# Moving the small SBUF tensors of a graph-convolution kernel behind the large ones

## The chip, the cores and the metric

One Trainium2 chip, all 8 cores. Each core runs the same program on its own 16 of the 128 graphs, and nothing is exchanged between cores. The metric is the device time in microseconds (us) of the slowest core. TensorE is the matmul engine, VectorE (DVE in the profile), ScalarE (ACT) and GpSimd (POOL) do the elementwise work, and SyncE (SP) issues every DMA.

## The reference, cut to what matters

For each graph, with node features x (128 nodes by 512) and an adjacency matrix adj (128 by 128):

```python
def hypergraph_conv(x, adj, W, b):
    H = (adj != 0); w = adj[0]                    # w: first row, one weight per hyperedge
    xw = x @ W.T
    Dn = 1 / (H @ w)      (0 where H @ w <= 0)
    Be = 1 / H.sum(axis=0)
    return Dn[:, None] * (H @ (Be[:, None] * (H.T @ xw))) + b

h = layer_norm(relu(hypergraph_conv(x, adj, W1, b1)), gamma, beta)     # 512 -> 1024
y = hypergraph_conv(h, adj, W2, b2)                                   # 1024 -> 512
out = layernorm(x + (y + x))
```

Everything is float32.

## The kernel before, in words

**Tiling.** The 16 graphs of a core are 4 batches of 4 graphs. D H B H^T depends on the adjacency alone, so it is built once per graph as one 128 by 128 operator G, whose transpose lies in `gt`. A batch goes through these steps:

1. *Operator.* VectorE makes the 0/1 matrix and its row scales (`edge_scales`), TensorE multiplies (`operator`, L305, reading `ht_sb` and `beht_w`), VectorE and ScalarE scale the product into `g_sb` (L677, L521), TensorE transposes (L313), ScalarE copies to `gt` (L530). `gth` (L538) and `gtl` (L700) are the rounded part and the rest of `gt`.
2. *Aggregation of x.* `aggregate_x`, L327: `x_ring` times `gt` in float32, 128 columns each, into `p_at`. ScalarE writes the rounded part `ath` (L542), VectorE the rest `atl` (L695).
3. *First projection.* `hidden`, L335, L336, L340: three products of 512 columns for each of 8 tiles and 4 input tiles (rounded by rounded, rest by rounded, rounded by rest). ScalarE applies bias and relu twice (`rh` L561, `rr` L566) and squares (`rq` L570). VectorE makes the rest `rl` (L896) and adds up `sums` (L749 to L761) for the layer norm.
4. *Second projection.* `project`, L463 to L465: again three products, now with `rh` and `rl` as weights and `w2h`, `w2l` moving. The layer norm is applied behind it: `centred` (L809, which reads the constant row `cbb`) and `ys` (L819, which reads `wbb`).
5. *Aggregation of y.* `yh` (ScalarE L630) and `yl` (VectorE L841) are multiplied by `gth` and `gtl` (L420 to L423), then the residual `resid` (L743, from x and `b2b`) is added (L850), statistics are taken (L856), and the last layer norm (GpSimd L995, L998; ScalarE L574) leaves the result in `t_sb`, which is stored.

The first batch also prepares the weights: `w1h`/`w1l` from stages that lie in `t_sb` and `resid`, `w2h`/`w2l` from stages in `x_sb1` and `t_sb`, and the rows `cbb` and `wbb`, which are sums over W2 with gamma and beta (`add_gamma` L710 and L714 into `centred`, `add_beta` L720 and L724 into `wbb`, `split_sum` L730). Every product's second operand in the code, `pe.matmul(out, weights, moving)`, is loaded as weights, and the third streams through.

**Order.** The order of every engine's instructions is written out by hand in one block per engine. All synchronisation is by semaphores. All DMAs go through SP's queue, in this order at the start: adjacency, half of x, first half of W1's first quarter, the other halves of both, W1's second quarter, the vectors, W1's third and fourth, W2's first half (into `x_sb1`), adjacency of batch 1; then, behind waits, W2's second half and b2.

**Addresses.** SBUF tensors are laid out in the order in which they are declared, each rounded up to 32 bytes, from 16512 bytes into each partition (which is a multiple of 64) to 224288. Nothing in the program but the address depends on the place of a declaration. In the kernel before, counting the remainder of each start address:

| tensors | start, modulo 64 | modulo 256 | modulo 512 |
|---|---|---|---|
| `w1h`, `w1l`, `w2h`, `w2l`, `ident`, `ones`, `ones_r` | 0 | 128 | 128 |
| `b2b`, `wbb`, `cbb` (behind `vectors_sb`, 96 bytes) | 32 | 224 | 224 |
| `adjt_sb`, `x_sb0`, `x_sb1`, `ht_sb` | 0 | 0 | 256 |
| `g_sb`, `gt`, `gth`, `gtl` (behind `beht_w`, 2064 bytes) | 32 | 32 | 288 |
| `ath`, `atl`, `rr`, `rh`, `rl`, `rq`, `sums` | 0 | 0 | 0 |
| `fold` (behind `own_sums`) | 32 | 32 | 288 |
| `centred`, `ys`, `yh`, `yl`, `resid`, `t_sb` | 0 | 64 | 320 |

Single tiles of these tensors are 512, 1024 or 2048 bytes apart, so a tile has its tensor's remainder. The exception is `beht_w`: its four graphs lie 516 bytes apart.

Of the kernel before, what the change touches and what calls it, by code (L numbers as in the profile page):

```python
# [12 lines left out]
P = 128  # L13
CORES = 8

GB = 4
# [9 lines left out]
def adj_resnorm_kernel(nc, x, adjt, w1t, vectors, w2t, b2, out):  # L26
# [10 lines left out]
    HT = DH // P  # L37
# [7 lines left out]
    BLOCKS = P // BLOCK  # L45
# [5 lines left out]
    with ExitStack() as ctx:  # L51
        def sb(name, shape, dt=F32):
            return ctx.enter_context(nc.sbuf_tensor(name, shape, dt))
# [13 lines left out]
        ident = sb("ident", [P, P])  # L67
        ones = sb("ones", [P, P])
        ones_r = sb("ones_r", [P, P], F32R)
        vectors_sb = sb("vectors_sb", [P, 3, HT])  # L70
        b1c, gammac, betac = (vectors_sb[:, i] for i in range(3))
        b2b = sb("b2b", [P, DI])

        wbb = sb("wbb", [P, DI])
        cbb = sb("cbb", [P, DI])
        neghalf = sb("neghalf", [P, GB])

        adjt_sb = sb("adjt_sb", [P, GB, P])
        x_ring = [sb(f"x_sb{i}", [P, DT, GB, P]) for i in range(2)]


        ht_sb = sb("ht_sb", [P, GB, P])
        beht_w = sb("beht_w", [P, GB, P + 1])
        g_sb = sb("g_sb", [P, GB, P])
        gt = sb("gt", [P, GB, P])
        gth = sb("gth", [P, GB, P], F32R)
        gtl = sb("gtl", [P, GB, P], F32R)
        small = sb("small", [P, 14, GB])


        ath = sb("ath", [P, DT, COLS], F32R)
# [7 lines left out]
        rq = sb("rq", [P, RS, COLS])  # L99
        sums = sb("sums", [P, 2, COLS])  # L100

        block_sums = sb("block_sums", [P, 2, GB * BLOCKS])
        row_sums = sb("row_sums", [P, 2, GB])
        own_sums = sb("own_sums", [P, 2 * GB, BLOCKS])
        fold = sb("fold", [P, P])
        own_block = sb("own_block", [P, BLOCKS])

        centred = sb("centred", [P, 2, DI])
        ys = sb("ys", [P, 2, DI])
# [1 line left out]
        yl = sb("yl", [P, 2, DI], F32R)  # L111
        resid = sb("resid", [P, GB, DI])
        t_sb = sb("t_sb", [P, GB, DI])
        STATS = 6
        bns = sb("bns", [P, GB, 2 * STATS])
        mean_var2 = sb("mean_var2", [P, GB, 2])
# [521 lines left out]
        def _(dve):  # L638
# [214 lines left out]
            def piece_statistics(piece):  # L853
                part = slice(0, STATS) if piece.cols.start == 0 else slice(STATS, 2 * STATS)
                dve.wait_ge(t_ready, piece.n + 1)
                dve.bn_stats(bns[:, piece.g, part], t_sb[:, piece.g, piece.cols]).then_inc(bns_ready, 1)  # L856

            def graph_statistics(piece):
                parts = STATS if piece.cols.start == 0 else 2 * STATS
                dve.wait_ge(bns_ready, piece.n + 1)  # L860
                dve.bn_aggr(mean_var2[:, piece.g], bns[:, piece.g, :parts]).then_inc(mean_var2_ready, 1)
# [155 lines left out]
def build_program(shapes):  # L1017
    nc = bass.Bass("TRN2", target_bir_lowering=False)
    ins = [nc.dram_tensor(name, shapes[name], F32, kind="ExternalInput").ap() for name in _INS]
    batches, tiles, _, graphs, _ = shapes["x"]  # L1020
    out = nc.dram_tensor("out", (batches, P, graphs, tiles * P), F32, kind="ExternalOutput").ap()
    adj_resnorm_kernel(nc, *ins, out)
    return nc
# [31 lines left out]
```

## Time and profile before

| | us |
|---|---|
| runs of the kernel before | 239.29, 239.41, 260.9 |
| their median | 239.41 |
| the profiled execution, own time | 238.95 |
| its span, slowest core (core 5) | 237.4 |
| spans of the eight cores | 235.5 to 237.4 |
| time outside the span | 1.6 |

The span is the time from a core's first instruction to its last; the own time also holds what lies around it. All rows below are of one execution, so sums are made against its 238.95 us.

### The profile page before, as it was taken

How to read it: one execution, taken by the hardware profiler on the slowest of the kernel's cores; microseconds unless marked ns; L12 is line 12 of the kernel's file. 1: busy time of each engine (PE TensorE's matmuls, PEld its weight loads, DVE VectorE, ACT ScalarE, POOL GpSimd, SP SyncE). 2: the span in 40 equal slices, each digit the busy share in tenths (PEclk: the TensorE clock that was granted, in tenths of full speed). 3: DMA queues.
4: the chain of work that ended last, by engine and by line, in shares of the span. 5: the costliest groups of instructions: out<-in, count | busy, mean ns of one | idle time of the engine just before them, and what ended most of it. 6: DMA issues, size and time to landing. Idle time of an engine off the chain costs nothing.

```text
span 237.3 us, 3828 instructions; the slowest of 8 cores (235.5 to 237.4 us)
## 1 busy us (share of the span) xinstructions
PE 221.2 (93%) x1065; PEld 182.6 (77%) x1065; DVE 181.5 (76%) x374; ACT 111.5 (47%) x189; POOL 25.2 (11%) x42
## 2 busy tenths in 40 slices
PE   7799899599898999999999999999999999999980
PEld 6686688488687888888888888888888888888770
DVE  3487999998989689984875489966876479657782
ACT  2476989511323688621222778620232886601121
POOL 1000000001102320001021130001022230001022
PEclk9999999889999999999999999999999999999996
DMA  5999210500000002700600004000000004000012
GB/s 106 291 270 303 55 44 0 180 0 1 0 3 0 0 1 99 302 0 0 177 4 0 0 3 178 0 1 3 0 0 0 4 0 178 0 3 0 0 71 107
DMA packets 6180, 14.15 MB, mean 60 GB/s; under 512 B 528, under 2 KB 528, under 8 KB 5776
## 3 DMA queue, kind: packets, MB, share of 16 engines
q1 hardware_dynamic: 6160, 13.91, 18.5%
q8 instruction: 9, 0.15, 0.2%
q14 instruction: 11, 0.09, 0.1%
HBM read 9.71 MB, written 4.19 MB: 59 GB/s over the span
## 4 chain that ended last, share of the span: by engine, by line
PE 61%; DVE 16%; issue 9%; DMA 6%; ACT 3%; SPq 2%; DVEq 1%; POOLq 0%; POOL 0%; ACTq 0%
PE p_main L336 9%; PE p_main L335 9%; PE p_main L340 9%; DMA x_sb<-w2t 6%; PE p_main L463 6%; PE p_main L465 6%; PE p_main L464 6%; PE p_at L327 3%; DVE w2l L704 2%; DVE ys L819 2%; PE p_stat L464 2%; PE p_stat L465 2%; PE p_stat L463 2%; DVE rl L896 1%; DVE sums L752 1%
## 5 line engine op out<-in xcount | busy, mean ns | idle before, releaser
L335 PE MATMUL p_main<-ath,w1h 128*128 128x512 f32 x128 | 51.1, 399 | 1.5 <-ACT rr L566 1.5
L336 PE MATMUL p_main<-ath,w1l 128*128 128x512 f32 x128 | 50.5, 395 | 0.0
L340 PE MATMUL p_main<-atl,w1h 128*128 128x512 f32 x128 | 49.9, 395 | 0.0
L463 PE MATMUL p_main<-w2h,rh 128*128 128x512 f32 x96 | 39.6, 413 | 0.0
L464 PE MATMUL p_main<-w2l,rh 128*128 128x512 f32 x96 | 38.5, 401 | 0.0
L465 PE MATMUL p_main<-w2h,rl 128*128 128x512 f32 x96 | 38.5, 401 | 0.0
L896 DVE TENSOR_TENSOR rl<-rr,rh 128x512 fp32r<-128x512 f32 x32 | 22.0, 687 | 11.4 <-ACT rr L566 11.0
L335 PEld LDWEIGHTS p_main<-ath,w1h 128*128 128x128 f32 x128 | 24.1, 188 | 7.4 <-issue 1.9
L630 ACT ACTIVATE yh<-ys 128x512 fp32r<-128x512 f32 x15 | 9.5, 632 | 40.7 <-DVE ys L819 40.7
L340 PEld LDWEIGHTS p_main<-atl,w1h 128*128 128x128 f32 x128 | 24.1, 188 | 5.7
L336 PEld LDWEIGHTS p_main<-ath,w1l 128*128 128x128 f32 x128 | 24.1, 188 | 5.4
L561 ACT ACTIVATE rh<-p_main,vectors_sb 128x512 fp32r<-128x512 f32 x32 | 21.8, 680 | 10.6 <-PE p_main L340 10.5
L542 ACT ACTIVATE ath<-p_at 128x512 fp32r<-128x512 f32 x16 | 9.5, 595 | 28.5 <-PE p_at L327 28.5
L465 PEld LDWEIGHTS p_main<-w2h,rl 128*128 128x128 f32 x96 | 18.5, 192 | 4.4
L566 ACT ACTIVATE rr<-p_main,vectors_sb 128x512 f32<-128x512 f32 x32 | 21.7, 679 | 0.0
L570 ACT ACTIVATE rq<-rr 128x512 f32<-128x512 f32 x32 | 20.3, 633 | 2.9
L463 PEld LDWEIGHTS p_main<-w2h,rh 128*128 128x128 f32 x96 | 18.5, 192 | 3.9 <-issue 0.2
L464 PEld LDWEIGHTS p_main<-w2l,rh 128*128 128x128 f32 x96 | 18.5, 192 | 3.8
L995 POOL TENSOR_TENSOR small<-small,neghalf 128x1 f32<-128x1 f32 x16 | 12.1, 755 | 84.3 <-DVE small L865 84.3
L574 ACT ACTIVATE t_sb<-t_sb,small 128x512 f32<-128x512 f32 x15 | 12.2, 810 | 15.6 <-POOL small L998 15.6
L327 PEld LDWEIGHTS p_at<-gt,x_sb 128*128 128x128 f32 x128 | 16.4, 191 | 2.7 <-issue 1.5
L327 PE MATMUL p_at<-gt,x_sb 128*128 128x128 f32 x128 | 16.8, 276 | 1.1 <-DVE atl L695 1.1
(125 smaller groups left out, 338.3 us busy)
## 6 DMA issues: line engine op xcount, KB each, us to landing
x_sb<-x SPq DMA_DIRECT2D x3, 1024.0 KB, 6.3
out<-t_sb SPq DMA_DIRECT2D x3, 1024.0 KB, 4.3
adjt_sb<-adjt SPq DMA_DIRECT2D x4, 256.0 KB, 4.5
x_sb<-x SPq DMA_DIRECT2D x2, 512.0 KB, 7.0
resid<-w1t SPq DMA_DIRECT2D x2, 512.0 KB, 10.8
x_sb<-w2t SPq DMA_DIRECT2D x1, 1024.0 KB, 14.8
t_sb<-w2t SPq DMA_DIRECT2D x1, 1024.0 KB, 9.6
out<-t_sb SPq DMA_DIRECT2D x4, 256.0 KB, 2.5
```

The lines of the kernel that those rows point to most:

```text
L327: last = pe.matmul(p_at[dt % 2][:, g * P:(g + 1) * P], x_ring[b % 2][:, dt, g], gt[:, g], start=True, stop=True)
L335: pe.matmul(p_main[ht % MAIN][:], w1h[:, dt, cols], ath[:, dt], start=dt == 0, stop=False)
L336: pe.matmul(p_main[ht % MAIN][:], w1l[:, dt, cols], ath[:, dt], start=False, stop=False)
L340: last = pe.matmul(p_main[ht % MAIN][:], w1h[:, dt, cols], atl[:, dt], start=False, stop=dt == DT - 1)
L463: pe.matmul(acc, rh[:, ht, rows], w2h[:, ht, piece.cols], start=ht == 0, stop=False)
L464: pe.matmul(acc, rh[:, ht, rows], w2l[:, ht, piece.cols], start=False, stop=False)
L465: last = pe.matmul(acc, rl[:, ht, rows], w2h[:, ht, piece.cols], start=False, stop=ht == HT - 1)
L561: act.activation(rh[:, ht], p_main[ht % MAIN][:], ACT.Relu, bias=bias).then_inc(rh_ready, 1)
L566: act.activation(rr[:, ht % RS], p_main[ht % MAIN][:], ACT.Relu, bias=bias).then_inc(r_ready, 1)
L570: act.activation(rq[:, ht % RS], rr[:, ht % RS], ACT.Square).then_inc(q_ready, 1)
L574: act.activation(t_sb[:, g], t_sb[:, g], ACT.Identity, bias=bias2[:, g:g + 1], scale=rstd2[:, g:g + 1]).then_inc(norm_ready, 1)
L896: dve.tensor_tensor(rl[:, ht], rr[:, ht % RS], rh[:, ht].bitcast(F32), ALU.subtract)\
```

## The change

The ten small tensors are declared behind the large ones and nothing else is changed: the same instructions in the same order on each engine, the same waits, the same shapes.

```diff
         ones_r = sb("ones_r", [P, P], F32R)
-        vectors_sb = sb("vectors_sb", [P, 3, HT])
-        b1c, gammac, betac = (vectors_sb[:, i] for i in range(3))
         b2b = sb("b2b", [P, DI])
...
         cbb = sb("cbb", [P, DI])
-        neghalf = sb("neghalf", [P, GB])
...
         ht_sb = sb("ht_sb", [P, GB, P])
-        beht_w = sb("beht_w", [P, GB, P + 1])
         g_sb = sb("g_sb", [P, GB, P])
...
         gtl = sb("gtl", [P, GB, P], F32R)
-        small = sb("small", [P, 14, GB])
...
-        block_sums = sb("block_sums", [P, 2, GB * BLOCKS])
-        row_sums = sb("row_sums", [P, 2, GB])
-        own_sums = sb("own_sums", [P, 2 * GB, BLOCKS])
         fold = sb("fold", [P, P])
-        own_block = sb("own_block", [P, BLOCKS])
...
         t_sb = sb("t_sb", [P, GB, DI])
+        vectors_sb = sb("vectors_sb", [P, 3, HT])
+        b1c, gammac, betac = (vectors_sb[:, i] for i in range(3))
+        neghalf = sb("neghalf", [P, GB])
+        beht_w = sb("beht_w", [P, GB, P + 1])
+        small = sb("small", [P, 14, GB])
+        block_sums = sb("block_sums", [P, 2, GB * BLOCKS])
+        row_sums = sb("row_sums", [P, 2, GB])
+        own_sums = sb("own_sums", [P, 2 * GB, BLOCKS])
+        own_block = sb("own_block", [P, BLOCKS])
         STATS = 6
         bns = sb("bns", [P, GB, 2 * STATS])
```

Behind the change every large tensor has the remainder 0 modulo 64 and 128 modulo 256 and modulo 512, since each is a multiple of 512 bytes long and the first lies at 16512. The small tensors keep the remainders modulo 64 that they had.

## Rows read from the trace of the kernel before

**Rows 1.** The page: busy time by engine; DMA busy tenths in 40 slices.

```profile
PE 221.2 (93%) x1065; PEld 182.6 (77%) x1065; DVE 181.5 (76%) x374; ACT 111.5 (47%) x189; POOL 25.2 (11%) x42
...
DMA  5999210500000002700600004000000004000012
```

**Rows 2.** The chain of waits by line: from 0 to 74.5, to 213, to 237.4 us.

```profile
by line: issue 21.7%; DMA x_sb<-w2t 19.2%; DVE centred L714 6.2%; DVE w2l L704 5.5%; DVE rl L896 4.7%; DVE sums L752 4.6%; DVE wbb L724 4.3%; DVE ys L819 3.1%; DVE centred L809 3.0%; DVE sums L761 2.9%; ACT yh L630 2.6%; SPq L250 2.5%; DVE 
...
by line: PE p_main L336 16.2%; PE p_main L340 16.1%; PE p_main L335 16.1%; PE p_main L463 10.0%; PE p_main L465 9.9%; PE p_main L464 9.9%; PE p_at L327 5.1%; PE p_stat L464 2.7%; PE p_stat L463 2.7%; PE p_stat L465 2.7%; PE p_agg L420 1.9%; 
...
by line: issue 18.5%; DVE ys L819 6.2%; PE p_at L463 5.8%; PE p_at L465 5.8%; PE p_at L464 5.8%; ACT yh L630 5.3%; DVE t_sb L850 4.9%; DVE centred L809 3.3%; DVE yl L841 3.1%; DVE bns L856 3.0%; PE p_agg L420 2.9%; PE p_stat L415 2.8%; POOL
```

**Rows 3.** Timeline of TensorE: start us, duration us, instruction, count.

```profile
129.12 0.40 PE L335 MATMUL p_main<-ath,w1h 128*128 128x512 f32 x1
...
130.52 0.40 PE L335 MATMUL p_main<-ath,w1h 128*128 128x512 f32 x1
...
120.11 0.39 PE L421 MATMUL p_agg<-yh,gtl 128*128 128x512 f32 x1
...
120.57 0.40 PE L463 MATMUL p_stat<-w2h,rh 128*128 128x512 f32 x1
...
121.96 0.39 PE L463 MATMUL p_stat<-w2h,rh 128*128 128x512 f32 x1
...
105.14 1.05 PE L327 MATMUL p_at<-gt,x_sb 128*128 128x128 f32 x8
...
106.26 0.39 PE L464 MATMUL p_main<-w2l,rh 128*128 128x512 f32 x1
...
92.62 0.61 PE L305 MATMUL p_prep<-beht_w,ht_sb 128*128 128x129 f32 x4
...
93.74 0.39 PE L336 MATMUL p_main<-ath,w1l 128*128 128x512 f32 x1
...
8.11 1.28 PE L292 MATMUL p_agg<-ones 128*128 128x128 f32 x10
```

**Rows 4.** Groups by line and form: count, busy us, mean ns of one.

```profile
L730 DVE TENSOR_TENSOR yl<-centred,yh 128x512 fp32r<-128x512 f32 x1 | 0.7, 691 | 0.0
L730 DVE TENSOR_TENSOR yl<-wbb,yh 128x512 fp32r<-128x512 f32 x1 | 0.7, 691 | 0.2 <-ACT yh L619 0.2
...
L714 DVE SCALAR_TENSOR_TENSOR centred<-x_sb,vectors_sb,centred 128x512 f32<-128x512 f32 x3 | 2.3, 751 | 0.3
L724 DVE SCALAR_TENSOR_TENSOR wbb<-x_sb,vectors_sb,wbb 128x512 f32<-128x512 f32 x3 | 2.2, 743 | 0.0
...
L841 DVE TENSOR_TENSOR yl<-ys,yh 128x512 fp32r<-128x512 f32 x15 | 10.4, 692 | 4.1 <-ACT yh L630 3.5
...
L700 DVE TENSOR_TENSOR gtl<-gt,gth 128x512 fp32r<-128x512 f32 x4 | 2.7, 682 | 0.0
...
L335 PEld LDWEIGHTS p_main<-ath,w1h 128*128 128x128 f32 x128 | 24.1, 188 | 6.9 <-issue 1.5
```

**Rows 5.** Windows, one tile's instructions: stretch, length, VectorE busy (count) first; wbb, then cbb.

```profile
21.00:74.40 53.40, 8.64 (x12) 1.24 (x2) 1.00 0.17 43
...
213.30:237.40 24.10, 3.00 (x4) 0.00 (x0) 0.94 0.17 44
...
21.00:74.40 53.40, 2.21 (x3) 0.58 (x1) 1.00 0.17 43
...
213.30:237.40 24.10, 2.95 (x4) 0.00 (x0) 0.94 0.17 44
```

**Rows 6.** DMA: two windows (last: share, GB/s), the issue of W2, a wait.

```profile
9.00:15.00 6.00, 5.53 (x40) 4.86 (x39) 3.38 (x7) 4.39 (x9) 0.00 (x0) 1.00 1.03 334
17.00:20.80 3.80, 3.80 (x22) 3.19 (x21) 2.90 (x4) 1.58 (x3) 0.00 (x0) 1.00 0.97 341
...
x_sb<-w2t SPq DMA_DIRECT2D x1, 1024.0 KB, 14.3
...
ACT w2h L556 <- DMA x_sb<-w2t: 1.5, 1, 1.5
```

## The prediction

> **What bounds the kernel now.** Read the page first: TensorE is busy for 93% of the span, VectorE for 76%, and DMA is busy only in the first seven slices and in short bursts later [rows 1]. An average does not say which engine ends what, so the chain of waits comes next, cut at the two places where its character changes [rows 2]. Up to 74.5 us it is a mixed chain: first the load of W2 into `x_sb1` (19.2%), then mostly VectorE (L714, L704, L896, L752, L724, L819, L809). From 74.5 to 213 us it is TensorE alone, matmul behind matmul. From 213 us on it is mixed again, with VectorE's L819, L850 and L809 in it. So three prices matter: a DMA byte before 20.8 us, a VectorE nanosecond in the outer stretches, and the step from one matmul to the next in the middle.
>
> **What the change does.** No instruction, wait or DMA is added, removed or moved; only start addresses change. Of the large tensors, eight get another remainder modulo 64, from 32 to 0: `b2b`, `wbb`, `cbb`, `g_sb`, `gt`, `gth`, `gtl` and `fold`. All others lay at a multiple of 64 already. What else changes is position modulo 256 and 512: every large tensor now has the same remainder, 128. The effect can only come through durations, and the trace lets most of them be compared with an unlike twin, because half of the tensors sit at 0 now and the eight at 32.
>
> *VectorE.* The best pair is L730: the same instruction once with `centred` (remainder 0) and once with `wbb` (32) as input, 691 ns and 691 ns [rows 4]. L714 reads and writes `centred`, L724 reads and writes `wbb`, both from the same `x_sb1` stage: 751 against 743 ns, so the tensor at 32 is the quicker one by 8 ns. L700, whose three operands all lie at 32, takes 682 ns where L841 with three at 0 takes 692. The offset costs nothing that these rows show. I take 0. For the bounds I use the largest difference between twins, 10 ns, in both directions. It counts where VectorE is on the chain. `wbb` has 12 instructions from 21 to 74.4 us and 4 in the tail, `cbb` 3 and 4, of which one (L829) reads both [rows 5]; add 5 of `b2b` (four residuals in the first stretch, one in the tail, by the order in the code), 2 of `g_sb` and 1 of `gtl`: 16 + 7 - 1 + 5 + 3 = 30. So 30 x 10 ns = 0.3 us at most, either way. ScalarE's few instructions on these tensors in those stretches lie largely beside VectorE and are inside this bound.
>
> *TensorE, the aggregation of x.* L327 streams `gt`, at 32. From the start of a run of eight to the start of the second matmul behind it is 106.26 - 105.14 = 1.12 us. L305 streams `beht_w`, whose graphs lie at 0, 516, 1032 and 1548 bytes, so at remainders 0, 4, 8 and 12; two runs of four are 93.74 - 92.62 = 1.12 us, with 129 columns instead of 128 [rows 3]. Same time, so I take 0. The clock of the rows is 10 ns; two readings can be off by 20 ns together. There are 16 such runs of eight, 14 to 16 of them not hidden: 16 x 20 ns = 0.3 us either way.
>
> *TensorE, the products of 512 columns.* L335 (weights at 128 modulo 512, moving at 0): 6 steps in 130.52 - 129.12 = 1.40 us, 233 ns. L463 to L465 (weights at 0, moving at 128): 6 steps in 121.96 - 120.57 = 1.39 us, 232 ns. L421 and L423 (weights at 288, moving at 320): 2 steps in 0.46 us, 230 ns [rows 3]. `gth` and `gtl` as weights cost no more than weights at a multiple of 64. I take 0. After the change both operands of each have the same remainder. That case stands in the trace once: L292 multiplies `ones` by `ones`. Ten take 1.28 us; less one full duration as L327 has it (eight in 1.05 us, and 1.05 - 7 steps of 0.111 = 0.27) that is 1.01 / 9 = 0.112 us a step, against 0.111 for L327. The difference is within the 10 ns of the clock, but I keep it as an upper end: 1% of the 138.9 us from 74.4 to 213.3 us, where TensorE alone is the chain, so +1.4 us; its lower end, by the same uncertainty, is -1.4 us.
>
> *DMA.* The first W2 half lands 14.3 us behind its issue, at 20.8 us, and ScalarE has waited 1.5 us for it; what it is late passes on along VectorE's chain [rows 2, 6]. It is the last of what is queued ahead. From 9 to 15 us mostly W1 arrives, into `t_sb` and `resid` at 64 modulo 256, at 334 GB/s; from 17 to 20.8 us W2 arrives into `x_sb1`, at a multiple of 256, at 341 GB/s [rows 6]. Behind the change both kinds lie at 128. The tensors that leave a multiple of 256 receive 256 + 512 + 512 + 1024 KB before 20.8 us, 2.36 MB, 6.9 us at 341 GB/s. If they fall to 334 GB/s, it is 2% of 6.9 us: +0.1 us. I take 0.1; the ends are 0 and, doubling it since 128 is farther from the multiple than 64, +0.3 us. Later loads and stores lie beside work and stay hidden, but for the last store: 256 KB are 0.8 us at 334 GB/s, and 2% of that is 0.02 us.
>
> The page DMA: Bandwidth & Descriptors of the Trainium skill, section "How a descriptor splits into AXI transactions", speaks against the change: a descriptor that starts off a multiple of 256 bytes pays for the unused bytes below its start. A row of 2048 bytes at 128 would be 68 beats instead of 64, and an estimate from that page would be 6.25% of 6.9 us, +0.4 us instead of +0.1. The 2% between the two windows, at 64, is no more than the rule's own 2 extra beats in 64 (3%), so the trace does not speak against it.
>
> **The sum.** 238.95 + 0 (VectorE) + 0 (L327) + 0 (matmul steps) + 0.1 (DMA) = 239.05 us on the scale of the profiled execution. The median of the runs, 239.41, is 0.46 above that execution, and the change is measured against medians: 239.41 + 0.1 gives 239.5. I say 239.4, since 0.1 is below what the two scales differ by.
>
> **Rivals.**
>
> *A. The offset of 32 costs a little everywhere and goes.* All the lower bounds of the two edits that the title names: -0.3 (VectorE) and -0.3 (L327), 239.4 - 0.6 = 238.8 us. For it speaks only the reading error; against it L730 and L700.
>
> *B. Equal remainders collide on TensorE (slower).* In the middle stretch each weight load of 188 ns runs beside the matmul before it and is hidden in a step of 233 ns [rows 3, 4]. If weights and moving data with the same start modulo 512 got in each other's way, part of the load would come out on the step. Place: the 138.9 us from 74.4 to 213.3 us, 138.9 / 0.233 = 596 steps. Price: 5% of the load is 9.4 ns a step, +5.6 us, 245.0 us. It decides (over 2%, 4.8 us) from 8 ns a step. Against it: the 1 ns of L292, and three unlike pairs of positions with the same step. For it: no row shows 512 columns with equal remainders. In its small form, at the +1.4 us above, it gives 240.8 us.
>
> *C. The positions now collide and will not (faster).* The same 9.4 ns a step given back: 239.4 - 5.6 = 233.8 us. For it speaks that nearly all pairs change together; against it, that pairs at distances of 128 and of 32 bytes step alike.
>
> *D. The start pays in full.* The W2 load later by 0.3 to 0.4 us and all of it kept: 239.8 us.
>
> **How the numbers follow.** No change at 239.4: 0.70. A: 0.08. D: 0.08. B's small form: 0.06; B in full: 0.04. C: 0.04. The range takes the two engine bounds and the scatter of executions (0.46) below, 239.4 - 0.6 - 0.5 = 238.3, and above the DMA end, most of B's small form and a little scatter, 240.8. A measurement of this kernel tells about 2% from no change. Only B in full and C lie outside of that: faster 0.04, slower 0.05 (with 0.01 for an unknown cost), within 2% 0.91.
>
> **What would show it.** In the profile of the changed kernel L730's twins, L724 and L700 keep 691, 743 to 748 and 682 ns within 10 ns; the eight of L327 keep 1.12 us to the second matmul behind them; L335 and L463 keep 232 to 233 ns a step; the chain keeps its three parts; the first half of W2 lands between 20.7 and 21.2 us. The prediction is wrong if a step of 512 columns is at 225 ns or less or at 241 or more, if VectorE's 128x512 instructions move by over 3%, or if the W2 load lands over 1 us from where it did.

## The result and the profile after

| | before | after |
|---|---|---|
| median of 4 runs, us | 239.35 | 236.36 |
| lowest, us | 239.02 | 236.27 |
| spans of the cores in the profile, us | 235.5 to 237.4 | 233.3 to 235.4 |
| median span, cores 0 to 3 / 4 to 7, us | 236.5 / 237.0 | 234.1 / 234.0 |

The ratio is 0.9885, with a 95% interval of 0.9861 to 0.9909: 1.15% faster, about 2.75 us, with an interval of 2.2 to 3.3 us (the medians in the table are 3.0 us apart). Within 2% as forecast, but clear of noise, and below the range that was given (238.3 to 240.8). (One run of the kernel before, at 260.9, was disturbed; it is left out of the ratio, while the median in the table counts it.)

The page of the kernel after, busy time by engine and DMA by slice:

```profile
PE 218.6 (93%) x1065; PEld 182.5 (78%) x1065; DVE 181.4 (77%) x374; ACT 111.6 (47%) x189; POOL 25.0 (11%) x42
...
DMA  4989310410000000900500004000000004000022
```

Against [rows 1] one engine moved: TensorE is busy for 218.6 us instead of 221.2, 2.6 us less, with the same 1065 matmuls. VectorE stays at 181.4 against 181.5. The next view is the timeline of TensorE in the kernel after, at the places of [rows 3] and at both ends of the dense stretch (start us, duration us, instruction, count):

```profile
76.65 0.39 PE L337 MATMUL p_main<-ath,w1h 128*128 128x512 f32 x1
...
127.75 0.40 PE L423 MATMUL p_agg<-yh,gtl 128*128 128x512 f32 x1
127.98 0.39 PE L425 MATMUL p_agg<-yl,gth 128*128 128x512 f32 x1
128.21 0.39 PE L337 MATMUL p_main<-ath,w1h 128*128 128x512 f32 x1
...
128.89 0.39 PE L337 MATMUL p_main<-ath,w1h 128*128 128x512 f32 x1
...
130.25 0.39 PE L337 MATMUL p_main<-ath,w1h 128*128 128x512 f32 x1
...
202.23 0.39 PE L465 MATMUL p_main<-w2h,rh 128*128 128x512 f32 x1
```

(Two lines were added ahead, so L335 is now L337, and so on.) From 128.89 to 130.25 there are 6 steps in 1.36 us, 227 ns each; before it was 1.40 us, 233 ns [rows 3]. The dense stretch, from the first L337 of the second batch to the first L465 of the last, takes 202.23 - 76.65 = 125.58 us. The same two places before:

```profile
75.15 0.39 PE L335 MATMUL p_main<-ath,w1h 128*128 128x512 f32 x1
...
203.40 0.39 PE L463 MATMUL p_main<-w2h,rh 128*128 128x512 f32 x1
```

203.40 - 75.15 = 128.25 us. The difference is 2.67 us, which accounts for the gain of the change. On each of the eight cores the stretch takes 128.24 or 128.25 us before and 125.57 to 125.62 us after, and in both kernels the clock is granted in full in it (1.00). It holds 288 products of 512 columns of the first projection, 192 of the second and 27 of the aggregation of y, 507 in all, so a product got 2.67 / 507 = 5.3 ns shorter in the mean.

The 10 ns of the printed timeline are coarse for a step, so from here on steps are taken from the starts in the trace, in whole nanoseconds, as the mean over all eight cores of those steps between neighbours that are under 260 ns (longer ones hold a wait, or stand just behind products of 128 columns). "First projection" is the three products of `hidden` (2849 steps before), "second" those of `project` (2503), "y" the three of `aggregate_y` (192), "x" is L327 (904). "Dense" is the length of the dense stretch as above, in us, the median of the eight cores:

| steps, ns | first | second | y | x | dense, us |
|---|---|---|---|---|---|
| before | 232.9 | 232.5 | 231.6 | 112.4 | 128.25 |
| after | 227.3 | 227.9 | 228.9 | 112.4 | 125.58 |

From these steps, 288 x 5.6 + 192 x 4.6 + 27 x 2.7 ns is 2.6 us of the 2.67. In the kernel after, runs of steps read 227, 226, 227, 227, 226, 227; before they scatter between 228 and 241. The weight load itself kept its 188 ns. The granted clock is not what changed: over the whole span, the median over the cores of each half was 0.990 and 0.987 before, 0.985 and 0.986 after.

VectorE's twins, to compare with [rows 4] (by form: count, busy us, mean ns):

```profile
L843 DVE TENSOR_TENSOR yl<-ys,yh 128x512 fp32r<-128x512 f32 x15 | 10.4, 692 | 4.1 <-ACT yh L632 3.5
...
L702 DVE TENSOR_TENSOR gtl<-gt,gth 128x512 fp32r<-128x512 f32 x4 | 2.7, 682 | 0.0
...
L716 DVE SCALAR_TENSOR_TENSOR centred<-x_sb,vectors_sb,centred 128x512 f32<-128x512 f32 x3 | 2.3, 752 | 0.3
L726 DVE SCALAR_TENSOR_TENSOR wbb<-x_sb,vectors_sb,wbb 128x512 f32<-128x512 f32 x3 | 2.2, 743 | 0.0
```

L702's three tensors moved from 32 to 0 modulo 64: 682 ns before and after. L726 likewise, 743 and 743. So the eight tensors that the change aligns to 64 bytes gave VectorE nothing. A surprise is where the gain is: in L337, whose weights did not move at all, and in L465, whose moving operand did not move.

### The profile page after: what moved, and what is told of

Same layout as the page of the kernel before. It is cut to its first block, busy times and chain, and to the rows that moved or that the text cites. A ratio compares the mean times of both kernels' runs of the same rounds, so it can differ in the third digit from the quotient of the medians.

```text
span 235.4 us, 3828 instructions; the slowest of 8 cores (233.3 to 235.4 us)
## 1 busy us (share of the span) xinstructions
PE 218.6 (93%) x1065; PEld 182.5 (78%) x1065; DVE 181.4 (77%) x374; ACT 111.6 (47%) x189; POOL 25.0 (11%) x42
## 4 chain that ended last, share of the span: by engine, by line
PE 60%; DVE 16%; issue 9%; DMA 7%; ACT 3%; SPq 2%; DVEq 1%; POOLq 0%; POOL 0%; ACTq 0%
PE p_main L342 9%; PE p_main L337 9%; PE p_main L338 9%; DMA x_sb<-w2t 7%; PE p_main L465 6%; PE p_main L467 6%; PE p_main L466 6%; PE p_at L329 3%; DVE w2l L706 2%; DVE ys L821 2%; PE p_stat L465 2%; PE p_stat L467 2%; PE p_stat L466 2%; DVE rl L898 1%; DVE sums L754 1%
## 5 line engine op out<-in xcount | busy, mean ns | idle before, releaser
L337 PE MATMUL p_main<-ath,w1h 128*128 128x512 f32 x128 | 51.0, 399 | 2.5 <-ACT rr L568 2.5
L465 PE MATMUL p_main<-w2h,rh 128*128 128x512 f32 x96 | 38.7, 404 | 0.8 <-DVE rl L898 0.4
L467 PE MATMUL p_main<-w2h,rl 128*128 128x512 f32 x96 | 37.5, 391 | 0.0
L466 PE MATMUL p_main<-w2l,rh 128*128 128x512 f32 x96 | 37.4, 390 | 0.0
L337 PEld LDWEIGHTS p_main<-ath,w1h 128*128 128x128 f32 x128 | 24.5, 191 | 7.9 <-issue 2.9
L465 PEld LDWEIGHTS p_main<-w2h,rh 128*128 128x128 f32 x96 | 18.1, 188 | 4.9 <-issue 1.6
L467 PEld LDWEIGHTS p_main<-w2h,rl 128*128 128x128 f32 x96 | 18.0, 188 | 3.9
```

What stands on the lines that cost most here:

```text
L337: pe.matmul(p_main[ht % MAIN][:], w1h[:, dt, cols], ath[:, dt], start=dt == 0, stop=False)
L465: pe.matmul(acc, rh[:, ht, rows], w2h[:, ht, piece.cols], start=ht == 0, stop=False)
L466: pe.matmul(acc, rh[:, ht, rows], w2l[:, ht, piece.cols], start=False, stop=False)
L467: last = pe.matmul(acc, rl[:, ht, rows], w2h[:, ht, piece.cols], start=False, stop=ht == HT - 1)
```

## The experiments

Every experiment inserts tensors that nothing uses ("pads") in front of named tensors, and changes nothing else. The weights `w1h`, `w1l`, `w2h`, `w2l` lie at 128 modulo 512 before and after. "Middle group" is `ath`, `atl`, `rr`, `rh`, `rl`, `rq`, `sums`, which lay at 0 and now lie at 128. Each pad is a line more, so L337 of the kernel after is L339 behind two pads, and L335 of the kernel before is L337 in experiment 11. The last column of the tables, "dense", is the length of the dense stretch in us. Within one kernel its eight cores agree to 0.1 us, so it tells more than the device time does: 128.25 is the kernel before, 125.58 the changed one.

**1. All at 32 modulo 64.**

```diff
+        sb("pad0", [P, 8])          # 32 bytes
         w1h = sb("w1h", [P, DT, DH], F32R)
```

> The changed kernel with 32 bytes in front of everything: all large tensors at 32 modulo 64 and 160 modulo 512, still all alike. Theory A (a start off a multiple of 64 is what costs): steps of 512 columns at 232 ns or more, about 239 us or slower. Theory B (what counts is that the large tensors have the same start modulo 512 as each other, not which): steps at 227 ns, 236.4 us.

**2. The middle group back at 0.**

```diff
+        sb("pad0", [P, 96])         # 384 bytes
         ath = sb("ath", [P, DT, COLS], F32R)
...
+        sb("pad1", [P, 32])         # 128 bytes
         fold = sb("fold", [P, P])
```

> The changed kernel with ath, atl, rr, rh, rl, rq, sums back at 0 modulo 512, all else at 128, everything at a multiple of 64. Theory A: 227 ns a step, 236.4 us. Theory B: these tensors differ again from w1h, w1l, w2h, w2l, so 232 ns a step and about 239 us.

**3. Only the eight back at 32 modulo 64.** The pads are 32 bytes ahead of `b2b`, `g_sb` and `fold`, and 480 behind each group, so that all others keep their place modulo 512.

```diff
+        sb("pad0", [P, 8])
         b2b = sb("b2b", [P, DI])
...
+        sb("pad1", [P, 120])
         adjt_sb = sb("adjt_sb", [P, GB, P])
```

> The changed kernel with only the eight tensors (b2b, wbb, cbb, g_sb, gt, gth, gtl, fold) back at 32 modulo 64, at 160 modulo 512; all others at 128. Theory A: 232 ns a step, about 239 us. Theory B: the 512-column products use none of the eight but gth and gtl, so 227 ns for L337 to L342 and L465 to L467, 236.4 to 236.8 us.

**4. The kernel before with only the eight moved to a multiple of 64.** The same six pads, in the kernel before.

> The kernel before with only the eight tensors moved by 32 bytes to a multiple of 64, all others at their old remainders modulo 512 (weights 128, middle group 0, y group 320, x 256). Theory A: 227 ns a step and 236.4 us. Theory B: 232 ns and 239.3 us.

| | ratio to before (95%) | us | first | second | y | dense |
|---|---|---|---|---|---|---|
| 1 all at 32 | 0.988 (0.986 to 0.99) | 236.09 | 227.2 | 227.9 | 228.7 | 125.59 |
| 2 middle at 0 | 1.0003 (0.9992 to 1.0013) | 238.77 | 232.9 | 232.7 | 230.5 | 128.21 |
| 3 eight at 32 | 0.9886 (0.9869 to 0.9903) | 236.06 | 227.5 | 227.8 | 230.7 | 125.71 |
| 4 before, eight at 64 | 1.0011 (0.9983 to 1.0039) | 238.81 | 232.6 | 232.5 | 230.5 | 128.09 |

(The kernel before ran at a median of 238.88 us beside these.) Theory A is out, from four sides. With no large tensor at a multiple of 64 the whole gain is there (1). With every large tensor at a multiple of 64 it is gone (2, 4). What carries it is the middle group's place against the others. A row of experiment 2, timeline of TensorE:

```profile
129.23 0.39 PE L339 MATMUL p_main<-ath,w1h 128*128 128x512 f32 x1
...
130.63 0.39 PE L339 MATMUL p_main<-ath,w1h 128*128 128x512 f32 x1
```

Six steps in 1.40 us, 233 ns, as before the change. In experiment 3 only the y products are slow again, at 230.7: there `gth` and `gtl` lie 32 bytes (modulo 512) from `yh` and `yl`, and nothing else of TensorE's long products changed. It costs 0.13 us of the dense stretch. But the distance of their own operands does not decide the y products alone: in experiments 2 and 4 `gth`, `gtl`, `yh` and `yl` start alike, and the y steps are at 230.5 all the same. They stand in short groups between projection products that are slow there. Why they follow them stays open; they are 24 steps of a core.

The middle group is read by TensorE (`ath`, `atl` moving, `rh`, `rl` as weights), but ScalarE and VectorE write and read it at the same time, so the disturbance could come from them. The next three kernels take it apart.

**5. Only `ath` and `atl` at 0.**

```diff
+        sb("pad0", [P, 96])
         ath = sb("ath", [P, DT, COLS], F32R)
...
+        sb("pad1", [P, 32])
         rr = sb("rr", [P, RS, COLS])
```

> The changed kernel with only ath and atl (moving operands of L337 to L342) at 0 modulo 512. Theory B1 (TensorE alone: a matmul's moving operand against its own or the next weights): L337 to L342 at 232 ns, L465 to L467 at 227. Three dense batches have 288 such steps: 5 ns each is 1.5 us, so about 1.4 us above the changed kernel. Theory B2 (TensorE against tensors that VectorE and ScalarE work on at the same time): no change in the steps, time of the changed kernel.

**6. Only `rh` and `rl` at 0.** The same two pads, ahead of `rh` and of `rq`.

> The changed kernel with only rh and rl (weights of L465 to L467) at 0 modulo 512. Theory B1: L465 to L467 at 232 ns, L337 to L342 at 227, some 240 dense steps by 5 ns, about 1.2 us above the changed kernel. Theory B2: the steps of L337 to L342 slow down instead, since rh and rl are written beside them.

**7. Only `rr`, `rq` and `sums` at 0.** 384 bytes ahead of `rr` and of `rq`, 128 ahead of `rh` and of `fold`.

> The changed kernel with only rr, rq and sums (never read by TensorE; ScalarE and VectorE write and read them beside the matmuls) at 0 modulo 512. Theory B1: all steps at 227 ns, time of the changed kernel. Theory B2: 232 ns a step and the time of the kernel before.

**8. The middle group at 384**, 256 bytes from the weights: 256 bytes ahead of `ath` and of `fold`.

> The changed kernel with ath, atl, rr, rh, rl, rq, sums at 384 modulo 512, 256 bytes from the weights in w1h, w1l, w2h, w2l. If alike modulo 256 is enough: 227 ns a step, time of the changed kernel. If it has to be 512: 232 ns and the time of the kernel before.

| | ratio to before (95%) | us | first | second | y | dense |
|---|---|---|---|---|---|---|
| 5 ath, atl at 0 | 0.9967 (0.9953 to 0.998) | 238.28 | 233.0 | 228.0 | 230.3 | 127.33 |
| 6 rh, rl at 0 | 0.9927 (0.9908 to 0.9946) | 237.34 | 227.2 | 232.5 | 229.2 | 126.49 |
| 7 rr, rq, sums at 0 | 0.9888 (0.9861 to 0.9915) | 236.28 | 227.3 | 227.9 | 228.7 | 125.57 |
| 8 middle at 384 | 0.9892 (0.9876 to 0.9908) | 236.53 | 227.2 | 227.9 | 228.7 | 125.58 |

(The kernel before at 238.99.) Theory B1 holds and B2 falls: each projection slows down when its own operand is moved and only then, and the three tensors that TensorE never reads have no effect. The timelines of 5, then of 6, both of the first projection:

```profile
129.58 0.39 PE L339 MATMUL p_main<-ath,w1h 128*128 128x512 f32 x1
...
130.98 0.39 PE L339 MATMUL p_main<-ath,w1h 128*128 128x512 f32 x1
```

```profile
129.32 0.39 PE L339 MATMUL p_main<-ath,w1h 128*128 128x512 f32 x1
...
130.69 0.39 PE L339 MATMUL p_main<-ath,w1h 128*128 128x512 f32 x1
```

1.40 against 1.37 us for six steps. In the dense stretch experiment 5 loses 127.33 - 125.58 = 1.75 us (expected 1.4) and experiment 6 loses 0.91 us (expected 1.2); together 2.66 us, where experiment 2, which does both, lost 2.63 us. The two add up. The ratios say the same with less precision: 0.0082 and 0.0042 lost against the changed kernel's 0.9885, and 0.0118 in experiment 2. Experiment 8 shows that a distance of 256 is as good as none.

**9. The middle group at 192**, 64 bytes from the weights: 64 bytes ahead of `ath`, 448 ahead of `fold`.

> The changed kernel with ath, atl, rr, rh, rl, rq, sums at 192 modulo 512, 64 bytes from the weights and from w2h and w2l. Theory P256 (only alike modulo 256 is good, every other distance costs): 231 to 233 ns a step, time of the kernel before. Theory P-half (the cost grows with the distance, 128 being the worst): between 227 and 232 ns, about half of the gain left.

**10. The middle group at 160**, 32 bytes from the weights: 32 and 480 bytes.

> The same with the middle group at 160 modulo 512, 32 bytes from the weights. Theory P256: 231 to 233 ns and the time of the kernel before, as the 231 ns of L422 to L425 with gth 32 bytes off suggested. Theory P-half: nearly all of the gain left, 228 ns.

**11. The kernel before with the weights moved instead.**

```diff
+        sb("pad0", [P, 96])         # 384 bytes
         w1h = sb("w1h", [P, DT, DH], F32R)
...
+        sb("pad1", [P, 32])         # 128 bytes
         vectors_sb = sb("vectors_sb", [P, 3, HT])
```

> The kernel before with one pad in front: w1h, w1l, w2h, w2l at 0 modulo 512, where the middle group already lies; b2b, wbb, cbb, g_sb, gt, gth, gtl and fold stay at 32 modulo 64, the y group at 320. If only the distance within TensorE's pairs counts: 227 ns for the first and second projection and, with 11 dense steps left at 231, 236.3 to 236.8 us, the whole gain without any of the moves of the change. If the place of the small tensors or the multiple of 64 has a share: visibly above the changed kernel.

**12. The changed kernel with `w1l` alone at 0**: 384 bytes ahead of `w1l`, 128 ahead of `w2h`.

> The changed kernel with w1l alone at 0 modulo 512. Theory next (a matmul's moving reads are disturbed by the weight load for the next matmul, which runs beside it): only the step from L337 (beside it the load of w1l) to L338 rises to 232 ns; L338 to L342 and L342 to L337 stay at 227. Theory own (what counts is the matmul's own weights): only L338 to L342 rises. Either way one step of three, 96 dense ones by 5 ns, +0.5 us to the changed kernel.

| | ratio to before (95%) | us | first | second | y | dense |
|---|---|---|---|---|---|---|
| 9 middle at 192 | 0.997 (0.9959 to 0.9981) | 238.17 | 230.3 | 233.2 | 231.2 | 127.73 |
| 10 middle at 160 | 1.0021 (1.0009 to 1.0032) | 239.22 | 233.2 | 233.1 | 230.6 | 128.37 |
| 11 before, weights at 0 | 0.99 (0.9879 to 0.9922) | 236.36 | 227.8 | 228.4 | 231.5 | 125.97 |
| 12 w1l at 0 | 0.9942 (0.9914 to 0.997) | 237.24 | 231.4 | 227.9 | 228.8 | 126.80 |

(The kernel before at 238.87.) Of the 2.67 us in the dense stretch, the distance of 32 bytes costs 2.79, 64 costs 2.15 (four fifths), 128 costs 2.63 (experiment 2) and 256 nothing. Other distances were not run. So there is no slope from near to far, and theory P-half falls: 32 bytes off is as bad as 128. P256 holds but for the first projection at 64, where the mean is 230.3 ns instead of the 231 to 233 expected, with single steps anywhere from 225 to 237.

Experiment 11 is the cleanest proof of the cause. It contains no part of the change: the small tensors stay where they were, the eight stay at 32 modulo 64. One pad in front puts the weights at 0, where the middle group already was, and six steps take 1.36 us:

```profile
129.11 0.39 PE L337 MATMUL p_main<-ath,w1h 128*128 128x512 f32 x1
...
130.47 0.39 PE L337 MATMUL p_main<-ath,w1h 128*128 128x512 f32 x1
```

The ratio is 0.990, and that of the change, 0.9885, lies in its interval. In the dense stretch it has 2.28 of the 2.67 us. The y products stay slow (231.5), as forecast, and the steps of the two projections are 0.5 ns above those of the changed kernel.

Experiment 12 was to tell whether a matmul suffers from the load of the next weights, which runs beside it, or from the place of its own. It did not. Both theories expected one step of three to rise; two rose: the mean from L339 to L340 is 232.4 ns (the load of `w1l` beside it) and from L340 to L344 233.8 ns (its own weights in `w1l`), and only L344 to L339 stays fast, at 227.6. The printed timeline of experiment 12, from 129.34 on:

```profile
129.34 0.40 PE L339 MATMUL p_main<-ath,w1h 128*128 128x512 f32 x1
129.57 0.40 PE L340 MATMUL p_main<-ath,w1l 128*128 128x512 f32 x1
129.80 0.39 PE L344 MATMUL p_main<-atl,w1h 128*128 128x512 f32 x1
130.03 0.40 PE L339 MATMUL p_main<-ath,w1h 128*128 128x512 f32 x1
...
130.50 0.39 PE L344 MATMUL p_main<-atl,w1h 128*128 128x512 f32 x1
130.72 0.40 PE L339 MATMUL p_main<-ath,w1h 128*128 128x512 f32 x1
```

From 129.34 to 130.72 six steps take 1.38 us, between 1.36 and 1.40. The dense stretch is 1.22 us longer than in the changed kernel, about twice the 0.5 us expected, as two steps of three would give.

The places where one kind of product follows another say more. In experiment 3, a projection product whose moving operand and own weights both lie at 128 has the load of `gth`, at 160, beside it when a y product is next. That step takes 235 ns, behind the first projection (24 steps) and behind the second (40), where the kernel after has 227. In experiment 6 the step from the last product of the first projection (again both at 128) to L467, beside the load of `rh` at 0, has a median of 232 ns (32 steps; 227 in the kernel after). So the place of the next weights is enough to make a step slow. Whether a matmul's own weights count as well stays open. The slow step from L340 to L344 speaks for it, unless a lateness is carried over from one step to the next. The steps of experiment 6 from L469 (own weights at 0) to a y product, beside the load of `gth` at 128, disagree with each other: a median of 227 ns in 24 of them and of 232 in the other 16. From L469 to L331, beside the load of `x_sb` at 128, the median is 235 (64 steps). It makes no difference to what one would do.

## Why the prediction was wrong

- **VectorE: 0 (ends 0.3 either way).** Right. The twins kept their durations within 4 ns and the engine's busy time is 0.1 us apart.
- **L327: 0.** Right: 112.4 ns in the kernels before and after and 112.4 or 112.5 in eleven of the twelve experiments (112.7 in experiment 9), wherever `gt` and `x_sb` lay. These are products of 128 columns in plain float32, and their step shows no effect of the distance. L292, which multiplies `ones` by `ones`, has the same shape and type, so it could hardly have shown it either, and it had been taken as the one row on equal remainders. Which of the two, columns or type, makes the difference to the long products (which are of type F32R) was not separated.
- **The products of 512 columns: 0, with ends of 1.4 us either way.** This is the step that failed: -5.3 ns on 507 products of the dense stretch, -2.7 us, stood at 0. The mechanism had been named, as rival C ("the positions now collide and will not"), at a chance of 0.04 and priced at 9.4 ns on 596 steps, 233.8 us; it measured 5.3 ns on 507 and 236.4 us. (The 596 divide the whole middle stretch by one step, products of 128 columns included.) The reasoning against it was that three unlike pairs of positions stepped alike, at 230 to 233 ns. All three were unlike modulo 256 (by 128, 128 and 32 bytes), and experiments 2 and 10 show that any of these distances costs the same. The rows compared cases that all paid. No row of 512 columns showed a case that did not, and what was written for rival B, that no row shows 512 columns with equal remainders, should have counted for C as much. The sign of being wrong, a step of 225 ns or less, would have missed it too: the steps came to 227.
- **The range.** The lower end left out even the -1.4 us that the working had derived; with it, it would have been at 236.9, still above the measured 236.36.
- **DMA: +0.1.** No loss shows. ScalarE's first split of W2, which waits for the load, starts at a median of 20.6 us over the eight cores both before and after. In the slowest core of the kernel after it is later, but that core is another one (1, not 5). The page DMA: Bandwidth & Descriptors of the Trainium skill (section "How a descriptor splits into AXI transactions") would have it 0.4 us later by the prediction's estimate; no run here shows this, and the start of this stage varies by as much between experiments (19.5 to 20.9 us).
- **Multiples of 64.** Rival A tied a gain to the eight tensors that come to a multiple of 64. Experiments 1 to 4 show no effect of that multiple. Moving the eight alone changed the dense stretch by 0.13 us (experiment 3, against the kernel after) and 0.16 us (experiment 4, against the kernel before); of the eight, the products of 512 columns read only `gth` and `gtl`.

## What to carry to other kernels

Where a stream of TensorE products of 512 columns in type F32R is the bound, look at where the moving operand and the weights start in a partition, modulo 256 bytes, the weights that are loaded beside the product included. Alike, a step took 227 to 228 ns here, and at the distances that were run otherwise 230 to 233. Small tensors declared between large ones shift what follows, and a pad that nothing uses moves it back; which multiple they share did not matter here (all at 160 modulo 512 was as fast as all at 128). And when rows that differ in a property agree with each other, ask whether a row without the property is among them before taking the agreement as proof that it is harmless.

## What the runs showed of the hardware that was not expected

- A step of 512 columns depends on the distance of the operands' start addresses, modulo 256 bytes: 0 or 256 gives 227.2 to 228.4 ns, 32 gives 233.1 to 233.2, 64 gives 230.3 and 233.2, 128 gives 232.5 to 233.0 (means over eight cores, in the two projections). The float32 products of 128 columns, L327, stay at 112.4 to 112.7 ns.
- It is between operands of TensorE: `rr`, `rq` and `sums`, which only ScalarE and VectorE work on beside the matmuls, moved by 128 bytes without effect (experiment 7).
- The place of the weights that are loaded beside a product is enough: 235 ns against 227 (experiment 3, the steps before a y product). A weight load itself took 188 ns in the kernel before and in the kernel after.
- Even in the good position there is some scatter: in the second projection of the kernel after the mean is 227.9 ns where the median is 227.
